# An edge list laid out over 128 partitions instead of 125, and scattered 128 rows at a time

**Profiler page.** How to read it: one execution, slowest core, us unless ns; L and a number is a source line. 1 busy time by engine, 2 the same in 40 slices (tenths; PEclk the granted TensorE clock), 3 DMA queues, 4 the chain that set the end, 5 groups by cost and what they waited for, 6 DMA issues and landing times. The chain is left out here.

```text
span 2727.3 us, 45109 instructions
## 1 busy us (share of the span) xinstructions
PE 1948.6 (71%) x12655; PEld 1498.0 (55%) x12662; DVE 1536.6 (56%) x4357; ACT 328.0 (12%) x886; POOL 1526.4 (56%) x1479
## 2 busy tenths in 40 slices
PE   7663299726656468776877686768767776899998
PEld 3352277415544357555756575567556654555555
DVE  8875277538985478438743874387539653211222
ACT  0210032105022100010001000100010001121221
POOL 3887788770677567747773777377737773000000
PEclk8555699867976579787977898789878887899999
DMA  3000111310112222122222122212123221000000
GB/s 111 2 2 2 11 9 9 104 26 13 53 49 53 36 56 53 53 32 56 53 53 37 51 53 53 37 52 53 53 36 141 57 54 24 7 0 0 0 0 9
DMA packets 63655, 105.82 MB, mean 39 GB/s; under 512 B 30861, under 2 KB 43744, under 8 KB 62757
## 3 DMA queue, kind: packets, MB, share of 16 engines
q0 software_dynamic: 46912, 75.85, 13.5%
q1 hardware_dynamic: 16610, 28.20, 2.9%
HBM read 87.57 MB, written 15.94 MB: 38 GB/s over the span
## 5 line engine op out<-in xcount | busy, mean ns | idle before, releaser
L1485 POOL DMA_INDIRECT arena<-node_rows,idx x1116 | 1071.2, 960 | 600.3 <-issue 256.4
L1327 PE MATMUL ps<-arena,scratch 128*128 128x145 f32 x3720 | 696.4, 340 | 212.2 <-issue 100.1
L1327 PEld LDWEIGHTS ps<-arena,scratch 128*128 128x128 f32 x3720 | 585.6, 221 | 324.6 <-issue 319.6
L1431 DVE TENSOR_SCALAR scratch<-lane,rec,logits 128x128 f32<-128x128 f32 x1860 | 533.0, 365 | 327.0 <-PE ps L1327 321.0
L1689 PE MATMUL ps<-arena,h_sb 128*128 128x512 f32 (+1 forms) x720 | 262.9, 523 | 16.2 <-DVE h_sb L1771 16.2
L668 POOL DMA_INDIRECT sorted_edges<-rec,idx x180 | 234.9, 1305 | 59.8 <-issue 54.7
L482 POOL DMA_INDIRECT paired_edges<-attr_part,idx x170 | 214.2, 1260 | 88.5 <-issue 88.5
L1284 PE MATMUL ps<-scratch,arena 128*128 128x80 bf16 (+1 forms) x3456 | 201.2, 216 | 71.4 <-DVE scratch L1368 53.6
L1284 PEld LDWEIGHTS ps<-scratch,arena 128*128 x3456 | 178.4, 103 | 93.9 <-issue 87.4
L1689 PEld LDWEIGHTS ps<-arena,h_sb 128*128 128x128 f32 x720 | 135.8, 190 | 138.7 <-issue 114.8
L734 PE MATMUL ps<-scratch 128*128 128x128 f32 x536 | 130.1, 325 | 88.1 <-DVE scratch L710 79.1
(11 more groups left out here) (340 smaller groups left out, 2059.1 us busy)
## 6 DMA issues: line engine op xcount, KB each, us to landing
arena<-node_rows,idx POOLq DMA_INDIRECT x1116
edge_counts<-arena SPq DMA_DIRECT2D x1, 6400.0 KB, 19.8
arena<-edge_counts SPq DMA_DIRECT2D x1, 6400.0 KB
node_rows<-h_sb SPq DMA_DIRECT2D x10, 320.0 KB, 3.6
sorted_edges<-rec,idx POOLq DMA_INDIRECT x180
paired_edges<-attr_part,idx POOLq DMA_INDIRECT x170
sorted_edges<-rec SPq DMA_DIRECT2D x1, 2112.0 KB, 18.7
rec<-sorted_edges SPq DMA_DIRECT2D x1, 2112.0 KB, 7.6
```

Source lines behind the costliest of these rows:

```text
L1327: mm = pe.matmul(g.ps[:, bass.ds(at + hd * g.HEAD, STEP)], hot[:, c % HOTS, hd, :], ring[:, c % SLOTS, :], start=False, stop=True, skip_gr ...
L1431: last = dve.tensor_scalar(hot[:, k, hd, :], g.lane[:], g.rec[:, ch, R_DLO:R_DLO + 1], lg[:, ch, hd:hd + 1], ALU.is_equal, ALU.mult)
L1485: pool.indirect_dma_start(ring[:, ch % SLOTS, 0:D], None, g.table, bass.IndirectOffsetOnAxis(ap=g.idx[:, 0, ch:ch + 1], axis=0)).then_inc( ...
```

**Old kernel.**

- median of three runs: 2734.7 us
- the profiled execution: 2729.11 us, span 2727.3 us
- PE matmul busy: 1948.6 us (71%)
- DVE (VectorE) busy: 1536.6 us (56%)
- POOL (GpSimd) busy: 1526.4 us (56%)
- ACT (ScalarE) busy: 328.0 us (12%)
- L482, scatters of pairs, x170: 214.2 us busy, 1260 ns mean
- L668, scatters of edges, x180: 234.9 us busy, 1305 ns mean
- L1485, gathers of the attention layers, x1116: 1071.2 us busy, 960 ns mean

**Reference program.**

```python
# x (1250, 128); src, dst (21250); edge_attr_16 (21250, 16); edge_weight1 (21250, 1)
h = relu(layernorm(x))
x = x + L0(h)    # xj = w * h[dst]; xn = leaky(segment_sum(xj, src)); out = h2 @ Wo + xn @ Wn, then normed over the graph
h = relu(layernorm(x))
x = x + L1(h)    # attention, 4 heads: softmax over the edges of each dst, edges and self loops
h = relu(layernorm(x))
x = x + L2(h)    # 5 attention layers, 2 heads, with edge attributes; self loops with zero attributes
h = relu(layernorm(x))
x = x + L3(h)    # 12 steps: agg = segment_sum(h[src], dst) / deg; h += (tanh(mlp(agg)) - decay * h) * dt
```

**Patch.** The edge list becomes 128 partitions of 166 columns; the two edges left over stand in column 166 of partitions 0 and 1, filled by small loads of their own. The columns from 167 to 169 are padding, which is counted nowhere and not scattered. The self loops are laid out as 128 x 10, so the 30 nodes of padding have a loop too. The scatters have 128 rows, and there are 167 and 177 of them. In column 166 the 126 rows without an edge are sent to a spare row behind the list (`spill` holds its number for them, 0 for the others). All other operations on the edge list go over 128 partitions in place of 125.

```diff
-    EA = E + N
-    UP = 125
-    UE, UN = E // UP, N // UP
+    EA = E + NP
+    UN = T
+    UF, ODD = E // P, E % P
+    UE = -(-(UF + 1) // 10) * 10
     UC = UE + UN
...
-    sorted_d = nc.dram_tensor("sorted_edges", [P * NCH, REC], F32).ap()
-    pairs_d = nc.dram_tensor("paired_edges", [P * NC2, PAIR], F32).ap()
+    sorted_d = nc.dram_tensor("sorted_edges", [P * NCH + 1, REC], F32).ap()
+    pairs_d = nc.dram_tensor("paired_edges", [P * NC2 + 1, PAIR], F32).ap()
...
+            for n, rows in enumerate((g.NC2, g.NCH)):
+                dve.tensor_scalar(g.spill[:, n:n + 1], g.part[:], float(g.ODD), float(P * rows), ALU.is_gt, ALU.mult)
...
-        sp.dma_start(g.ends_i[0:UP, 1, 0:UE], a["dst"].rearrange("(p c) -> p c", c=UE)).then_inc(g.s_ends, 16)
-        sp.dma_start(g.ends_i[0:UP, 0, 0:UE], a["src"].rearrange("(p c) -> p c", c=UE)).then_inc(g.s_ends, 16)
-        sp.dma_start(g.w_in[0:UP, :], a["edge_weight1"].rearrange("(p c) o -> p (c o)", c=UE)).then_inc(g.s_w, 16)
-        sp.dma_start(g.attr_in[0:UP], a["edge_attr_16"].rearrange("(p c) k -> p c k", c=UE)).then_inc(g.s_attr, 16)
+        for side, name in ((1, "dst"), (0, "src")):
+            sp.dma_start(g.ends_i[:, side, 0:UF], a[name][0:whole].rearrange("(p c) -> p c", c=UF)).then_inc(g.s_ends, 16)
+        sp.wait_ge(g.s_self, 1)
+        for side, name in ((1, "dst"), (0, "src")):
+            sp.dma_start(g.ends_i[0:g.ODD, side, UF:UF + 1], a[name][whole:].unsqueeze(1)).then_inc(g.s_ends, 16)
+        sp.dma_start(g.w_in[:, 0:UF], a["edge_weight1"][0:whole].rearrange("(p c) o -> p (c o)", c=UF)).then_inc(g.s_w, 16)
+        sp.dma_start(g.w_in[0:g.ODD, UF:UF + 1], a["edge_weight1"][whole:]).then_inc(g.s_w, 16)
+        sp.dma_start(g.attr_in[:, 0:UF], a["edge_attr_16"][0:whole].rearrange("(p c) k -> p c k", c=UF)).then_inc(g.s_attr, 16)
+        sp.dma_start(g.attr_in[0:g.ODD, UF, :], a["edge_attr_16"][whole:]).then_inc(g.s_attr, 16)
...
+        pool.memset(g.ends_i[:, :, UF:UE], -1)
+        pool.memset(g.w_in[:, UF:UE], 0.0)
+        pool.memset(g.attr_in[:, UF:UE, :], 0.0)
         for side in range(2):
-            last = pool.iota(g.ends_i[0:UP, side, UE:UC], [[1, UN]], base=0, channel_multiplier=UN)
+            last = pool.iota(g.ends_i[:, side, UE:UC], [[P, UN]], base=0, channel_multiplier=1)
...
-        for col in range(UE):
+        for col in range(g.UF + 1):
...
-            pool.indirect_dma_start(g.pairs_d, bass.IndirectOffsetOnAxis(ap=pos[0:UP, col:col + 1], axis=0),
-                                    g.pair_in[0:UP, col, :], None).then_inc(g.got[col % LANES], 16)
+            pool.indirect_dma_start(g.pairs_d, bass.IndirectOffsetOnAxis(ap=pos[0:P, col:col + 1], axis=0),
+                                    g.pair_in[0:P, col, :], None).then_inc(g.got[col % LANES], 16)
...
-        for col in range(UC):
-            pool.wait_ge(g.got[col % LANES], g.pairs_put[col % LANES] + 16 * (col // LANES))
-            pool.indirect_dma_start(g.sorted_d, bass.IndirectOffsetOnAxis(ap=g.idx[0:UP, 0, col:col + 1], axis=0),
-                                    g.rec[0:UP, col, :], None).then_inc(g.got[col % LANES], 16)
+        for n, col in enumerate(put):
+            pool.wait_ge(g.got[n % LANES], g.pairs_put[n % LANES] + 16 * (n // LANES))
+            pool.indirect_dma_start(g.sorted_d, bass.IndirectOffsetOnAxis(ap=g.idx[:, 0, col:col + 1], axis=0),
+                                    g.rec[:, col, :], None).then_inc(g.got[n % LANES], 16)
```

More of the change, by code:

```diff
@@ L106, in graph_kernel @@
     NP = T * P
-    EA = E + N
-    UP = 125
-    UE, UN = E // UP, N // UP
+    EA = E + NP
+    UN = T
+    UF, ODD = E // P, E % P
+    UE = -(-(UF + 1) // 10) * 10
     UC = UE + UN
-    assert UP * UE == E and UP * UN == N and UC % 10 == 0
+    assert 0 < ODD < P and UC % 10 == 0
     USED = (EA + T * (P - 1)) // P
@@ L160, in graph_kernel @@
         degs = sb("degs", [P, T])
+        spill = sb("spill", [P, 2])
         walk = sb("walk", [1, NC2 // 2], I32)
@@ L203, in graph_kernel @@
         g.nc, g.a, g.out, g.N, g.D, g.T = nc, a, out, N, D, T
-        g.LAST, g.NP, g.E, g.EA, g.UP, g.UE = LAST, NP, E, EA, UP, UE
+        g.LAST, g.NP, g.E, g.EA, g.UE = LAST, NP, E, EA, UE
         g.UN, g.UC, g.CH, g.G, g.GC, g.NCH = UN, UC, CH, G, GC, NCH
@@ L209, in graph_kernel @@
         g.ident, g.ident16, g.identb, g.upper, g.lower, g.ones = ident, ident16, identb, upper, lower, ones
+        g.UF, g.ODD, g.spill = UF, ODD, spill
+        g.pair_rows = pairs_d[0:P * NC2].rearrange("(p c) k -> p c k", c=NC2)
         g.ones16, g.upper16, g.degs, g.walk, g.row_end = ones16, upper16, degs, walk, row_end
@@ L218, in graph_kernel @@
         g.SLOTS, g.H0, g.deep, g.offsets = SLOTS, H0, deep, offsets
-        g.chunk_rows = sorted_d.rearrange("(p c) k -> p c k", c=NCH)
+        g.chunk_rows = sorted_d[0:P * NCH].rearrange("(p c) k -> p c k", c=NCH)
         g.got = [ctx.enter_context(nc.semaphore(f"gathered{k}")) for k in range(LANES)]
@@ L294, in load_edges @@
 def load_edges(g, block):
-    a, UP, UE, UN, UC = g.a, g.UP, g.UE, g.UN, g.UC
+    a, UE, UN, UC = g.a, g.UE, g.UN, g.UC
     g.s_ends, g.s_w, g.s_attr, g.s_self = g.sem("ends_loaded"), g.sem("w_loaded"), g.sem("attr_loaded"), g.sem("self_loops")
@@ L306, in load_edges @@
     g.pair_in = flat[:, g.NC2 * PAIR:(g.NC2 + UE) * PAIR].rearrange("p (c k) -> p c k", k=PAIR)
+    UF, whole = g.UF, P * g.UF
     @block.sync
     def _(sp):
-        sp.dma_start(g.ends_i[0:UP, 1, 0:UE], a["dst"].rearrange("(p c) -> p c", c=UE)).then_inc(g.s_ends, 16)
-        sp.dma_start(g.ends_i[0:UP, 0, 0:UE], a["src"].rearrange("(p c) -> p c", c=UE)).then_inc(g.s_ends, 16)
-        sp.dma_start(g.w_in[0:UP, :], a["edge_weight1"].rearrange("(p c) o -> p (c o)", c=UE)).then_inc(g.s_w, 16)
-        sp.dma_start(g.attr_in[0:UP], a["edge_attr_16"].rearrange("(p c) k -> p c k", c=UE)).then_inc(g.s_attr, 16)
+        for side, name in ((1, "dst"), (0, "src")):
[7 more added lines that the diff above has]
+        sp.dma_start(g.attr_in[0:g.ODD, UF, :], a["edge_attr_16"][whole:]).then_inc(g.s_attr, 16)
         sp.wait_ge(g.s_zero2, 1)
-        sp.dma_start(g.pairs_d.rearrange("(p c) k -> p c k", c=g.NC2), g.rec2).then_inc(g.s_zero2, 16)
+        sp.dma_start(g.pair_rows, g.rec2).then_inc(g.s_zero2, 16)
         sp.wait_ge(g.s_zero, 1)
@@ L327, in pair_places @@
 def pair_places(g, block):
-    nc, UP, UE, T, NC2, KEYS = g.nc, g.UP, g.UE, g.T, g.NC2, g.KEYS
+    nc, UE, T, NC2, KEYS = g.nc, g.UE, g.T, g.NC2, g.KEYS
     B = 5
@@ L370, in _ @@
         c.step(last)
-        dve.wait_ge(g.s_ends, 32)
+        dve.wait_ge(g.s_ends, 64)
         for side in range(2):
-            last = dve.tensor_scalar(digits[0:UP, side, :], g.ends_i[0:UP, 1 - side, 0:UE], 7, None, ALU.arith_shift_right)
+            last = dve.tensor_scalar(digits[0:P, side, :], g.ends_i[0:P, 1 - side, 0:UE], 7, None, ALU.arith_shift_right)
         c.step(last)
-        c.step(dve.scalar_tensor_tensor(key[0:UP], digits[0:UP, 0, :], float(T), digits[0:UP, 1, :], ALU.mult, ALU.add))
+        c.step(dve.scalar_tensor_tensor(key[0:P], digits[0:P, 0, :], float(T), digits[0:P, 1, :], ALU.mult, ALU.add))
         for k in range(BATCHES):
             cols = slice(k * B, (k + 1) * B)
-            dve.tensor_tensor(hot[0:UP, cols, :], g.nodeid[0:UP, 0:KEYS].unsqueeze(1).broadcast_to([UP, B, KEYS]),
-                              key[0:UP, cols].unsqueeze(2).broadcast_to([UP, B, KEYS]), ALU.is_equal).then_inc(q["hot"], 1)
+            dve.tensor_tensor(hot[0:P, cols, :], g.nodeid[0:P, 0:KEYS].unsqueeze(1).broadcast_to([P, B, KEYS]),
+                              key[0:P, cols].unsqueeze(2).broadcast_to([P, B, KEYS]), ALU.is_equal).then_inc(q["hot"], 1)
         for side in range(2):
-            last = dve.tensor_scalar(digits[0:UP, 2 + side, :], g.ends_i[0:UP, 1 - side, 0:UE], P - 1, None, ALU.bitwise_and)
+            last = dve.tensor_scalar(digits[0:P, 2 + side, :], g.ends_i[0:P, 1 - side, 0:UE], P - 1, None, ALU.bitwise_and)
         c.step(last)
         for side in range(2):
-            dve.tensor_scalar(g.pair_in[0:UP, :, side], digits[0:UP, 2 + side, :], 1.0, None, ALU.add)
-        dve.wait_ge(g.s_w, 16)
-        dve.tensor_copy(g.pair_in[0:UP, :, 2], g.w_in[0:UP, :]).then_inc(q["rows"], 1)
+            dve.tensor_scalar(g.pair_in[0:P, :, side], digits[0:P, 2 + side, :], 1.0, None, ALU.add)
+        dve.wait_ge(g.s_w, 32)
+        dve.tensor_copy(g.pair_in[0:P, :, 2], g.w_in[0:P, :]).then_inc(q["rows"], 1)
         dve.wait_ge(q["counted"], 1)
@@ L421, in _ @@
             dve.wait_ge(q["summed"], k + 1)
-            dve.tensor_tensor(prod[0:UP, k % 2], bank[2 + k % 4][0:UP, 0:B * KEYS].rearrange("p (c b) -> p c b", c=B),
-                              hot[0:UP, k * B:(k + 1) * B, :], ALU.mult).then_inc(q["product"], 1)
+            dve.tensor_tensor(prod[0:P, k % 2], bank[2 + k % 4][0:P, 0:B * KEYS].rearrange("p (c b) -> p c b", c=B),
```

(90 more changed lines are left out.)

**Forecast.** GpSimd's two scatter passes were taken to bound the first quarter. Saving 45 us in the first and 37 of 48 in the second, less perhaps 3 for loads, gave net about 79 us: 2656 us expected, from 2638 to 2712.

**Effect.** Run time went down by 2.4%.

The changed kernel takes 2668.57 us, the median of four runs (2667.28 to 2677.08), against 2735.07 us before (2733.93 to 2742.12): a ratio of 0.9758, with a 95% interval of 0.9732 to 0.9784, or about 66 us less. The execution profiled took 2667.28 us, span 2665.5 us.

What follows compares the result with a forecast made beforehand.

Steps and rivals of the forecast that it cites:

- What bounds the kernel: First quarter of the span: GpSimd's two scatter passes, 47.2 to 311.7 and 313.6 to 606.4 us, set the time.
- The main cause: GpSimd's scatters in both passes: 128 rows instead of 125 cost some 950 ns each, not 1190, 243 ns less.
- The reason behind the price: GpSimd's scatters against gathers: row count, not size or direction of the transfer, explains the 243 ns between 1190 and 947.
- The two passes and the wait between them: GpSimd's passes: first 266 to 221 us, 45 saved; second 295 to 247, 48 saved, only VectorE's 37 us wait counting.
- The sum: Whole kernel: 45 us from the first pass, 37 from the second, perhaps 3 lost to loads; net about 79 us.
- The loads at the start: Kernel start: the loads of the odd column cost perhaps 3 us.
- The way to the other side: Rival, both passes: scatter price grows with rows to 1218 ns, added loads and waits cost 10 us; 2744 us; slower 0.05.

**Why the prediction was right in its direction, and where its sum fell short.**

**What bounds the kernel.** It was said that GpSimd's two passes of scatters set the time up to about 610 us. That held: next to nothing behind them changed (2110.5 us from VectorE's reading of the sorted list to the end before, 2112.1 us after). That reading moved from 616.8 to 553.4 us, by 63.4 us, and the span of the profiled executions fell by 61.8 us, from 2727.3 to 2665.5 us.

**The main cause.** It was said that a scatter of 128 rows would cost some 950 ns on GpSimd, as the gathers of 128 rows do, instead of 1190. It cost 958 and 961 ns in the two passes. With the kernel before left in its layout and only three idle partitions taken along in each scatter, the price was 962 ns and the time 2653.15 us, 0.9721 of before (0.9701 to 0.9741). The faster time thus comes from the row count of the scatters, 230 ns on each of some 344, and not from the new layout or from six scatters less.

**The reason behind the price was too loose.** The prediction took the row count as such for the difference between 1190 and 950 ns. That is true of 125 and 128, but fewer rows aren't dearer as such: with ten counts in turn, 64 rows cost 0.92 us, 128 rows 0.98, 125 rows 1.18, 124 rows 1.34 and 127 rows 2.56. What counts is the largest divisor up to 16: the rows go out in that many equal shares. The rule that the prediction quoted from the Trainium skill ("DMA: Bandwidth & Descriptors", "Why a DMA increments its semaphore by 16 and not by 1"), and took for no term of the sum, agrees with all ten. The prediction said that none of its rows showed the rule. The packets recorded in the traces do: each scatter of 125 rows in the first pass of the kernel before left five packets of 300 bytes (25 rows of 12 bytes), and each of 128 rows in the changed kernel 16 packets of 96 bytes (8 rows). The prediction also gave the second list's records 92 bytes; they have 88, which changes none of its terms.

**The two passes and the wait between them.** The first pass was put at 221 us; it took from 46.9 to 270.3 us (the last start at 269.4 and 0.95 us), 223 us. The second was put at 247 us, and of its 48 us saved only 37 were to count, as VectorE with the pair sums and block 0 would then come last. Both held in a kernel like the changed one in which each of the 126 rows of padding that are scattered goes to a spare row of its own, and not all to one: there the second pass ran from 270.2 to 518 us, 248 us, and VectorE read the sorted list without waiting at 537.3 us, 79.5 us earlier than before. The sum was 79 us. That kernel took 2649.96 us, 0.9696 of before (0.968 to 0.9712).

**What the sum lacked.** The sum gave 2656 us, and the change measured 2668.57 us. Up to VectorE's reading of the sorted list it saved 63 us and not 79, for a cost that no term stood for: the one spare row. In column 166, 126 of the 128 writes go to the same row of DRAM, and from the start of this scatter it takes 18.5 us until the list is read, against 2.7 us for the last scatter before and 3.0 us with a spare row for each. The pairs' column 166 is the last of its pass, so all of this delays the pair sums: VectorE began them at 293.2 us, and at 275.8 us with the collision gone. From there VectorE takes about as long in every kernel until it is ready for the sorted list: 262.2 us before (from 317.6 to 579.8, where its wait of 37.0 us begins), 260.2 us in the changed kernel and 261.5 us with a spare row for each. So the first pass was to bring the pair sums forward by 45 us, and brought 24.4; with the collision gone it brought 41.8. A row of padding that nobody reads was taken to be free; it is free for GpSimd, which issues it in 0.95 us, and not for whoever waits until it has landed. The sorted list's collision, of 20 us, cost nothing: with it alone removed, that list was read at 529.2 us instead of 540.1, and VectorE still came to it at 554.0 us instead of 553.4. That run's total of 2677.17 us (0.9796, 0.9765 to 0.9827) shows no gain either, but spreads over 18 us for a reason that stays open.

**The loads at the start.** The small loads of the two edges left over were given 3 us. The first scatter starts at 46.9 us, before at 47.2 us: they cost nothing.

**The way to the other side** was that scattering has its own price, which grows with the rows, to 1218 ns for 128, and so 2744 us in all. The price fell to 960.

**What to carry to other kernels.**

When GpSimd's indirect DMAs set the time, look at how their row count divides before anything else: here three rows of padding for 125 made each one 230 ns cheaper, and one row too few (127) made it 2.6 times as dear. Give every row of padding an address of its own: 126 writes to one row held up the transfer that closes a pass by 15.5 us. When one pass becomes faster, ask which other chain is next: VectorE, which had waited 37.0 us for the sorted list before the change, came last in the changed kernel and waited no more, so the second pass could give no more than these 37 us.

**What the hardware showed that was not expected.**

The 126 writes of one indirect DMA to the same row of DRAM held up its landing by 18.5 - 3.0 = 15.5 us. Spread over them that is an estimate of 0.12 us for each, as if they landed one after the other; the 20.3 us of the 88-byte records are of the same size. The packets of that scatter don't show the delay: they are recorded from 270.9 to 271.1 us, 16 of 96 bytes and some 24 ns each against 22 ns in the scatters before, while the list is read at 287.9 us. What holds the writes up behind the packets, no trace here shows.

A scatter on GpSimd grows dearer by the rows that one share has: 8 rows (128 in 16 shares) 0.98 us, 25 rows (125 in 5) 1.18, 31 rows (124 in 4) 1.34 and 127 rows in one share 2.56 us, which is 12 to 27 ns a row between neighbours. The packets show shares that carry no rows, too: beside the five packets of 300 bytes a scatter of 125 rows left 11 of 100 bytes, the size of 25 pieces of 4 bytes, and beside the four of 372 bytes a scatter of 124 rows left 12 of 124, the size of 31 such pieces. What these pieces hold, and whether they are what costs GpSimd more, no run shows.

The clock granted to TensorE differed between profiles from 80 to 280 us, after PE had been busy for 24.57 of the first 40 us in both: 1.00 (2.4 GHz) in the changed kernel and 0.50 (1.2 GHz) in the one with a spare row for each, as it was in the kernel before. These are the rows from 80 to 120 us (the stretch; us and instructions of PE, PE's weight loads, VectorE, ScalarE and GpSimd; granted clock; DMA share; GB/s), the changed kernel first:

```profile
80.00:120.00 40.00, 19.29 (x129) 10.98 (x130) 34.41 (x73) 8.39 (x23) 31.46 (x29) 1.00 0.02 2
```

```profile
80.00:120.00 40.00, 19.60 (x132) 11.28 (x133) 34.42 (x73) 8.70 (x23) 31.46 (x29) 0.50 0.02 1
```

GpSimd's first pass took as long at either level: its last scatter started at 269.4 us in the changed kernel and at 269.0 us in the other. The kernel at the lower clock was the faster one as a whole, for the reason given above, and its own runs took 2648.33 us at a mean clock of 0.817 and 2649.73 us at 0.858. In this stretch, which GpSimd bounds, the clock of PE was worth nothing.
